# Wider streams for the table products of a graph network, and one affine on another engine

## The chip, the cores and the metric

The kernel runs on one core of one Trainium2 chip. The metric is device time in microseconds for the whole program. Three runs of the kernel before gave 16019.68, 16028.51 and 16035.86 us; the median is 16028.51. One more execution was taken by the hardware profiler.

## The reference

Four graph layers run one after the other on 12500 nodes of 64 features and 212500 edges, each with a residual around it:

```python
h = jnp.maximum(_layernorm(x), 0.0)
x = x + L0(h, src, dst, edge_weight, ...)   # 3 x: h @ W[i], weighted sum over edges, + b, PReLU, (+ h_in), batch norm
h = jnp.maximum(_layernorm(x), 0.0)
x = x + L1(h, edge_index, edge_weight, ...) # 3 x: h @ W.T + b, normalised sum over edges, ReLU; 64 -> 128 -> 128 -> 64
h = jnp.maximum(_layernorm(x), 0.0)
x = x + L2(h, src, dst)                     # degree-normalised sum over edges
h = jnp.maximum(_layernorm(x), 0.0)
x = x + L3(src, dst, h, edge_attr_3, ...)   # attention: h @ W1, h @ W2, h @ W3, an edge MLP, softmax by target
```

In L0 the layers 1 and 2 add `h_in`, the layer's own input after the batch norm of the layer before: `h = gamma * (h - mean) * rsqrt(var + eps) + beta`, which the kernel writes as one affine (scale, bias) of the features.

## The kernel before

The program alternates node stages and gather passes. A node stage (12 of them, table `STAGES`, numbered f = 0 to 11) turns the features of all nodes into a table in DRAM or adds a residual. A gather pass (q = 0 to 7) fetches table rows of the edges' sources and sums them by target. Passes take nearly all of the time; a stage takes 28 to 108 us.

The 12500 nodes are 98 blocks of 128, worked in STEPS = 14 steps of SB = 7 blocks (SC = 896 nodes). A step of a table stage goes over the engines like this:

- VectorE, in stages that begin with a layer norm (f = 0, 4, 8, 10), writes normalised rows (L1061, L1062), two steps ahead.
- TensorE turns them (`turn_nodes`, L1582: seven transposes that read 128 rows).
- ScalarE (`prologue`, L746 to L762) writes the step's features `z` into one of two buffers `zbuf`, features on partitions: a copy of the transposes, a ReLU, or, in stages 1 to 3 ("affine"), the batch norm's affine of `agg` (L754). In stages 1 and 2 it first writes the same affine to `h_in` (L752), to be kept for the next layer's residual.
- TensorE multiplies (`multiply`, L1602): for each of the seven blocks `z` is the stationary operand (64 or 128 rows of features, 128 columns of nodes) and the weights stream as the moving operand, `wo` columns: 64 in stages 0, 1, 2 and 6, 128 in stages 4, 5 and 10. The result lies in PSUM, `prod[h]`, a pair of banks for each of two halves. In float32 each product is two instructions, so a step has 14. Stage 10 has a second product for every block (L1604), 64 columns, into `prod_w1[h]`.
- The rows of `z` are the width of the features: 64 in stages 0, 1, 2, 4 and 10, 128 in stages 5 and 6.
- VectorE takes the product out of PSUM (`finish`: a plain copy L1082 in stages 0 to 2, L1096, L1097 and L1100 in stages 5 and 6, L1086 and L1087 in stage 10) into `stage`, and SyncE stores it to the table.
- In stages 4, 5 and 6 TensorE also turns the finished rows (`turn_table`, L1616) and ScalarE copies them to `agg` (L770).
- GpSimd clears `agg` for the next sums behind ScalarE in stages 0, 1, 2 and 10 (`clear`, L648), and gathers (L652) once the table is stored.

The order is written out by hand: each engine has one queue, and semaphores tie them. `z_ready` counts ScalarE's steps, `z_used` TensorE's, `finished` VectorE's. A product waits for its `z` and for `finished` of two steps before; ScalarE writes `z` of step i + 1 once the product of step i - 1 is done. `bn_done` tells ScalarE that scale and bias of the batch norm (`bn`) are there. `bn_stage` (L1214 to L1229) is VectorE's work ahead of stages 1 to 3 and reads `h_in`.

In the passes TensorE has the window product L1642 and, in passes 1 to 5, the dense product L1658; passes 3 to 6 also run the edge layers (L1236 is VectorE's reciprocal in them).

Of the kernel before, what the change touches and what calls it, by code (L numbers as in the profile page):

```python
# [155 lines left out]
def build(nc, a):  # L156
# [3 lines left out]
    with ctx:  # L160
# [3 lines left out]
        def sem(name):  # L164
            return ctx.enter_context(nc.semaphore(name))
# [27 lines left out]
        guard = sb("guard", [P, 1])  # L193
        iota = sb("iota", [P, P])
        iota_p = sb("iota_p", [P, 1])
        l0_w = sb("l0_w", [D, 3, D])
        l0_b = sb("l0_b", [D, 3])
        l0_gamma = sb("l0_gamma", [D, 3])
        l0_beta = sb("l0_beta", [D, 3])
        l0_prelu = sb("l0_prelu", [D, 3])  # L200
        l1_w1 = sb("l1_w1", [D, 128])
        l1_w2 = sb("l1_w2", [P, 128])
        l1_w3 = sb("l1_w3", [P, 64])
        l1_b = sb("l1_b", [P, 320])
        l3_w = sb("l3_w", [D, 192])
        mlp = sb("mlp", [P, 2, 128])
        mlp_d = sb("mlp_d", [P, 2, 64])
        mlp_b = sb("mlp_b", [P, 2, 3])
# [91 lines left out]
        psum = ctx.enter_context(nc.psum_tensor("psum", [P, 8, 512], F32))  # L300
        flat = psum.rearrange("p b c -> p (b c)")
        prod = [flat[:, 1024 * h:1024 * h + SC] for h in range(2)]
        prod_w1 = [psum[:, 4 + h, 0:SB * 64] for h in range(2)]
        back = flat[:, 2048:2048 + SC]
        turned = flat[:, 3072:3072 + SC]

# [21 lines left out]
        pads_done = sem("pads_done")  # L328
        moved = sem("moved")
        consts = sem("consts")  # L330
        pool_own = sem("pool_own")
        dve_own = sem("dve_own")
        act_own = sem("act_own")
# [10 lines left out]
        w1_stored = [sem("w1_stored0"), sem("w1_stored1")]  # L344
        back_ready = sem("back_ready")
        init_done = sem("init_done")
        zero_done = sem("zero_done")
        idx_ready = sem("idx_ready")
        gathered_s = [sem(f"gathered{k}") for k in range(K)]
# [80 lines left out]
        def _(sp):  # L430

            sp.dma_start(xn[:], a["x"].rearrange("(b p) d -> p b d", p=P)).then_inc(x_loaded, 16)
            small_loads = [
                (l0_w[:], a["l0_w"].rearrange("l i o -> i l o")),
                (l0_b[:], a["l0_b"]), (l0_gamma[:], a["l0_gamma"]), (l0_beta[:], a["l0_beta"]),
                (l0_prelu[:], a["l0_prelu"].partition_broadcast(D)),
                (l1_w1[:], a["l1_w1"]), (l1_w2[:], a["l1_w2"]), (l1_w3[:], a["l1_w3"]),
                (l1_b[:], a["l1_b"].partition_broadcast(P)),
                (l3_w[:, 0:64], a["l3_w2"]), (l3_w[:, 64:128], a["l3_w3"]), (l3_w[:, 128:192], a["l3_w1"]),
                (mlp_d[0:3, 0, :], a["wd1"]), (mlp_d[3:6, 0, :], a["wd1"]),  # L440
# [188 lines left out]
        def _(pool):  # L629
# [15 lines left out]
            def clear(f, width):  # L645
                for i in range(STEPS):
                    pool.wait_ge(z_ready, f * STEPS + i + 1)
                    pool.memset(agg[0:width, i * SC:(i + 1) * SC], 0.0).then_inc(zero_done, 1)  # L648

            def gather(q, x, k):  # L650
# [68 lines left out]
        def _(act):  # L719
# [17 lines left out]
            def prologue(f, m, i, h):  # L737
                name, source, wi, wo, finish = STAGES[f]
                cols = agg[0:wi, bass.ds(i * SC, SC)]
                if f > 0 or not at_start(i, 2):  # L740

                    act.wait_ge(z_used, m - 1)
                z = zbuf[0:wi, h, :]
                if source == "norm":
                    act.wait_ge(h_turned, NORM_STAGES.index(f) * STEPS + i + 1)
                    act.copy(z, turned[0:D]).then_inc(z_ready, 1)  # L746
                elif source == "norm_only":
                    act.wait_ge(h_turned, NORM_STAGES.index(f) * STEPS + i + 1)
                    act.copy(cols, turned[0:D]).then_inc(z_ready, 1)
                elif source == "affine":  # L750
                    if f < 3:
                        act.activation(h_in[:, bass.ds(i * SC, SC)], cols, ACT.Identity, bias=bn[:, 5:6],  # L752
                                       scale=bn[:, 4:5])
                    act.activation(z, cols, ACT.Identity, bias=bn[:, 5:6], scale=bn[:, 4:5]).then_inc(z_ready, 1)  # L754
                elif source == "relu":
                    act.activation(z, cols, ACT.Relu).then_inc(z_ready, 1)
                elif f == len(STAGES) - 1:


                    act.activation(z, cols, ACT.Identity, bias=guard[:]).then_inc(z_ready, 1)  # L760
                else:
                    act.copy(z, cols).then_inc(z_ready, 1)  # L762
# [185 lines left out]
        def _(dve):  # L948
# [116 lines left out]
            def finish(f, i, h):  # L1065
# [18 lines left out]
                    dve.tensor_tensor(rows, hblk[:, h], part_b(deg[:, 1, :]), ALU.mult).then_inc(finished, 1)  # L1084
                elif how == "attention":
                    link(dve.tensor_copy(rows, ps))  # L1086
                    dve.tensor_copy(stage[:, h, SB * 128:SB * 192], prod_w1[h]).then_inc(finished, 1)  # L1087
                elif how in ("gcn", "gcn_first"):
                    at_b = {4: 0, 5: 128, 6: 256}[f]
                    bias = l1_b[:, at_b:at_b + wo].unsqueeze(1).to_broadcast([P, SB, wo])  # L1090
# [29 lines left out]
            def node_stage(f):  # L1120
                name, source, wi, wo, how = STAGES[f]

                stats_too = f + 1 in NORM_STAGES
                each = 2 * (LINKS[how] + (f in NORM_STAGES) + stats_too)

                ahead = 1 if how == "scaled" else 2
                if f in NORM_STAGES:
                    for i in range(ahead):
                        relu_steps(f, i, i)
                for j in own.turns(STEPS // 2, each, tail=1):  # L1130
                    half_of[0] = j
                    for h in range(2):
                        i = 2 * j + h
                        if f in NORM_STAGES and not (isinstance(i, int) and i + ahead >= STEPS):
                            relu_steps(f, i + ahead, (h + ahead) % 2)
                        finish(f, i, h)
                        if stats_too:
                            dve.wait_ge(finished, f * STEPS + i + 1)
                            norm_stats(i)
# [66 lines left out]
            def bn_stage(q):  # L1206

                dve.wait_ge(added, PASS0(q + 1))
                if q in DENSE_PASSES:
                    dve.wait_ge(dense_added, TILE0(q + 1))  # L1210
                for c in range(BN_PARTS):
                    cols = agg[0:D, c * BN_PART:(c + 1) * BN_PART]
                    dve.wait_ge(relu_done, q * BN_PARTS + c + 1)
# [48 lines left out]
                dve.wait_ge(e_stored, 16 * EDGE_TURN0(q) // 2)  # L1262

            link(dve.memset(small[:, 0:1], EPS))
            dve.wait_ge(x_loaded, 16)
            for i in own.turns(STEPS, 1):
                norm_stats(i)
# [291 lines left out]

        @block.tensor  # L1560
        def _(pe):
            WEIGHTS = {0: l0_w[:, 0, :], 1: l0_w[:, 1, :], 2: l0_w[:, 2, :], 4: l1_w1[:], 5: l1_w2[:], 6: l1_w3[:],
                       10: l3_w[:, 0:128]}

            pe.wait_ge(loaded, 16 * N_LOADS)
            pe.wait_ge(consts, 4)
            pe.wait_ge(dve_setup, 1)

            pe.matmul(setup_ps[:, 0:2], blk[:], mlp_b[:, :, 0], start=True, stop=True).then_inc(pe_setup, 1)
# [17 lines left out]
            def multiply(f, i, h):  # L1587
                name, source, wi, wo, how = STAGES[f]
                m = f * STEPS + i
                w = WEIGHTS.get(f)  # L1590
                pe.wait_ge(z_ready, m + 1)
                if f > 0 or not at_start(i, 2):

                    pe.wait_ge(finished, m - 1)
                if how.startswith("add"):
                    settle(pe)
                for b in range(SB):
                    z = zbuf[0:wi, h, b * P:(b + 1) * P]
                    if how.startswith("add"):
                        last = pe.transpose(prod[h][:, b * wo:(b + 1) * wo], z, ident[0:wi, 0:wo])  # L1600
                        continue
                    last = pe.matmul(prod[h][:, b * wo:(b + 1) * wo], z, w, start=True, stop=True)  # L1602
                    if how == "attention":
                        last = pe.matmul(prod_w1[h][:, b * 64:(b + 1) * 64], z, l3_w[:, 128:192], start=True, stop=True)  # L1604
                last.then_inc(z_used, 1)

            def turn_table(f, i, h):
# [366 lines left out]
```

## Time and profile before

| | |
|---|---|
| median of 3 runs | 16028.51 us |
| profiled execution | 16028.67 us, span 16026.8 us |
| TensorE matmul / weight load | 12511.8 us (78%) / 6935.1 us (43%) |
| VectorE, GpSimd, ScalarE | 10490.6, 11438.3, 3016.4 us |
| chain that ended last, by engine | TensorE 53%, VectorE 14%, DMA 11%, issue 11% |
| mean granted TensorE clock | 0.891 |

The profile gives every instruction with its start, length, engine and line. "PE" is TensorE's matmul, "PEld" its weight load, "DVE" VectorE, "ACT" ScalarE, "POOL" GpSimd. The granted clock is the share of TensorE's full 2.4 GHz that the chip allows in a stretch; its two levels here are 1.00 and 0.50 (1.2 GHz). The lengths of single matmuls overlap, as they are pipelined, so a stretch is best divided by its count. The chain is the work that ended last, followed back from the end: each piece was released by the one before it.

### The profile page before, as it was taken

The numbers are of one execution on the slowest core, as the hardware profiler recorded it, in microseconds if no ns is written. First come the engines' busy times: TensorE is split into PE (matmuls) and PEld (weight loads), VectorE is DVE, ScalarE is ACT, GpSimd is POOL, SyncE is SP. The second block draws the span as 40 slices with busy tenths as digits, with TensorE's granted clock in tenths as the row PEclk, the third lists the DMA queues.
The fourth block names the chain that finished last, engine by engine and source line by source line (L and its number), as shares of the span: only waits on it lengthen the run. The fifth ranks groups of instructions, "written<-read, shape, count | busy, mean of one in ns | idle before, by whom it ended". The sixth has DMA issues, their size and how long they took to land.

```text
span 16026.8 us, 281228 instructions
## 1 busy us (share of the span) xinstructions
PE 12511.8 (78%) x54826; PEld 6935.1 (43%) x54826; DVE 10490.6 (65%) x32727; ACT 3016.4 (19%) x4249; POOL 11438.3 (71%) x11204
## 2 busy tenths in 40 slices
PE   5654544468887888788888888886666668999998
PEld 3332333233343334444544453333222226777776
DVE  6655555556565556777676756676555556888888
ACT  0000000010001000333233323332222221222222
POOL 5777777767775777477767767775777774777775
PEclk9999999999987998899899979996555557999998
DMA  7811111146654665577677756664111114566664
GB/s 295 356 17 15 15 15 15 15 115 191 192 166 142 189 187 157 181 237 233 204 224 229 234 174 198 198 200 108 33 33 33 33 33 114 153 153 152 152 153 121
DMA packets 1508304, 2269.60 MB, mean 142 GB/s; under 512 B 728651, under 2 KB 932811, under 8 KB 1488940
## 3 DMA queue, kind: packets, MB, share of 16 engines
q1 hardware_dynamic: 1065744, 1740.76, 33.9%
q0 software_dynamic: 417280, 476.00, 15.0%
q10 hardware_dynamic: 24348, 42.84, 0.8%
q8 instruction: 289, 4.73, 0.1%
q14 instruction: 643, 5.27, 0.1%
HBM read 1926.62 MB, written 331.85 MB: 141 GB/s over the span
## 4 chain that ended last, share of the span: by engine, by line
PE 53%; DVE 14%; DMA 11%; issue 11%; POOL 6%; DVEq 4%; ACT 1%; POOLq 0%; SPq 0%; ACTq 0%
PE psum L1658 16%; PE psum L1642 11%; DMA a_d<-wide 9%; DVE wide L1236 7%; POOL ring L652 6%; PE psum L1818 4%; PE psum L1714 3%; PE psum L1717 3%; PE psum L1844 3%; PE psum L1833 3%; DVEq L1163 2%; PE psum L1721 2%; DVE agg L1160 2%; PE psum L1602 2%; DVE ring L1146 2%
## 5 line engine op out<-in xcount | busy, mean ns | idle before, releaser
L652 POOL DMA_INDIRECT ring<-table,idx x10592 | 10505.9, 992 | 3900.5 <-issue 2888.8
L1642 PE MATMUL psum<-ring 128*64 128x128 f32 (+1 forms) x17856 | 4240.5, 345 | 2621.1 <-issue 1017.6
L1160 DVE TENSOR_TENSOR agg<-psum,agg 64x128 f32 (+1 forms) x10592 | 3001.0, 283 | 3818.1 <-PE psum L1642 3439.3
L1642 PEld LDWEIGHTS psum<-ring 128*64 128x64 f32 (+1 forms) x17856 | 2493.5, 180 | 5085.2 <-issue 3508.1
L1658 PE MATMUL psum<-xn_flat,stage 128*64 128x512 f32 (+3 forms) x8820 | 4070.0, 588 | 8.6 <-DMA xn_flat<-a_d 5.4
L1146 DVE TENSOR_SCALAR ring<-iota,dst_l,weight 128x128 f32<-128x128 f32 x7264 | 2534.9, 350 | 748.6 <-issue 498.9
L1658 PEld LDWEIGHTS psum<-xn_flat,stage 128*64 128x64 f32 (+1 forms) x8820 | 1321.1, 172 | 1353.1 <-issue 1308.2
L1236 DVE RECIPROCAL wide<-wide 128x512 f32<-128x512 f32 x416 | 1389.8, 3341 | 0.7
L726 ACT COPY idx<-src_i 128x16 int32 (+1 forms) x558 | 112.9, 202 | 6662.2 <-PE psum L1642 6608.1
L1721 PE MATMUL psum<-hist_hi,stage 128*128 128x98 bf16 x3344 | 793.6, 243 | 407.2 <-DVE hist_hi L1285 393.8
L677 POOL DMA_INDIRECT a_d<-wide x544 | 880.5, 1619 | 171.7 <-issue 166.6
L1284 DVE TENSOR_SCALAR stage<-iota_b,hist_f 128x128 bf16<-128x128 bf16 x3344 | 894.5, 268 | 0.0
L1285 DVE TENSOR_SCALAR hist_hi<-iota_b,hist_f 128x98 bf16<-128x98 bf16 x3344 | 893.7, 267 | 0.0
L1721 PEld LDWEIGHTS psum<-hist_hi,stage 128*128 128x128 bf16 x3344 | 327.8, 100 | 1276.6 <-DVE hist_hi L1285 772.6
L808 ACT ACT_TABLE_LOAD x416 | 533.7, 1283 | 1065.7 <-DVE wide L1238 1061.6
L1717 PE MATMUL psum<-wide,blk 128*128 128x512 f32 x832 | 550.7, 749 | 43.3 <-ACT wide L798 37.5
L1714 PE MATMUL psum<-wide,mlp 6*128 6x512 f32 (+1 forms) x832 | 577.6, 781 | 2.9 <-ACT wide L808 1.3
L1146 DVE TENSOR_SCALAR ring<-iota,dst_l 128x128 f32<-128x128 f32 x1664 | 461.5, 278 | 144.7 <-PE psum L1642 139.0
L802 ACT ACT_TABLE_LOAD x415 | 532.4, 1283 | 10.2 <-issue 1.6
L808 ACT ACTIVATE wide<-wide,mlp_b 128x512 f32<-128x512 f32 x416 | 338.2, 813 | 988.1 <-DVE wide L1238 985.6
L1844 PE MATMUL psum<-wide 128*64 128x128 f32 x3328 | 494.7, 282 | 0.0
L798 ACT ACTIVATE wide<-psum,centred 128x512 f32<-128x512 f32 x416 | 285.8, 687 | 898.0 <-PE psum L1714 891.7
(249 smaller groups left out, 11778.8 us busy)
## 6 DMA issues: line engine op xcount, KB each, us to landing
xn_flat<-a_d SPq DMA_DIRECT2D x1960, 512.0 KB
a_d<-wide SPq DMA_DIRECT2D x9, 25088.0 KB, 176.1
ring<-table,idx POOLq DMA_INDIRECT x10592
wide<-in_dst_rows SPq DMA_DIRECT2D x208, 512.0 KB
stage<-table SPq DMA_DIRECT2D x490, 128.0 KB
wide<-w_table SPq DMA_DIRECT2D x1664, 32.0 KB
wide<-edge_d SPq DMA_DIRECT2D x208, 256.0 KB
wide<-mask_d SPq DMA_DIRECT2D x416, 128.0 KB
```

The costliest lines, as they stand in the source:

```text
L652: pool.indirect_dma_start(gathered[:, k, 0:PASS_WIDTH[q]], None, table, bass.IndirectOffsetOnAxis(ap=idx[:, x, k:k + 1], axis=0))\
L1146: dve.tensor_scalar(onehot[:, k % ONEHOTS, :], iota[:], dst_l[:, bass.ds(col, 1)], scale, ALU.is_equal, ALU.mult).then_inc(onehot_ready, 1)
L1160: dve.tensor_tensor(to, (window3[k % 2] if q == 7 else window[k % 4])[0:w], to, ALU.add).then_inc(added, 1)
L1236: own.step(dve.reciprocal(e_sd, e_sd))
L1284: dve.tensor_scalar(hist_lo[:, k % HIST_RING, :], iota_b[:], hist_f[:, 0, k:k + 1], None, ALU.is_equal)
L1285: dve.tensor_scalar(hist_hi[:, k % HIST_RING, :], iota_b[:, 0:BLOCKS], hist_f[:, 1, k:k + 1], None, ALU.is_equal).then_inc(hist_ready, 1)
L1642: pe.matmul(window[k % 4][0:w], gathered[:, k, 0:w], onehot[:, k % ONEHOTS, :], start=True, stop=True)\
L1658: last = pe.matmul(dense[x][0:w, 0:cols], t_ring(job % SLOTS, w)[:, j, :], a_ring[:, e % SLOTS, j, 0:cols], start=job == 0 and j == 0, sto ...
L1714: pe.matmul(e_prod, w, x, start=True, stop=True).then_inc(e_mm, 1)
L1717: pe.matmul(e_var, blk[:], e_sq, start=True, stop=True).then_inc(e_mm, 1)
L1721: pe.matmul(hist, hist_lo[:, k % HIST_RING, :], hist_hi[:, k % HIST_RING, :], start=False, stop=False)\
L1844: last = pe.matmul(to, w1_win[:, h * GROUP + k, :], spread[:, 4 * s + j, :], start=False, stop=k == GROUP - 1, skip_group_check=True)
```

## The change

All table products stream 128 columns. Where a table has 64, the weights are read 128 wide: the next layer's weights (stages 0 and 1), or spare columns that VectorE sets to zero at the start (stages 2, 6 and 10's second product). The surplus 64 columns of each block land where the next block's result goes and are overwritten by it; the last block's lie in the bank's unused end. The affine that is kept as `h_in` moves from ScalarE to VectorE, which does it ahead of the `finish` of the same step, and GpSimd's clear and `bn_stage` wait for it too.

```diff
-        l0_w = sb("l0_w", [D, 3, D])
+        l0_w = sb("l0_w", [D, 4, D])
...
-        l1_w3 = sb("l1_w3", [P, 64])
+        l1_w3 = sb("l1_w3", [P, 128])
...
-        l3_w = sb("l3_w", [D, 192])
+        l3_w = sb("l3_w", [D, 256])
...
-        prod_w1 = [psum[:, 4 + h, 0:SB * 64] for h in range(2)]
+        prod_w1 = [psum[:, 4 + h, :] for h in range(2)]
...
                 for i in range(STEPS):
                     pool.wait_ge(z_ready, f * STEPS + i + 1)
+                    if STAGES[f][1] == "affine":
+                        pool.wait_ge(h_kept, (f - 1) * STEPS + i + 1)
                     pool.memset(agg[0:width, i * SC:(i + 1) * SC], 0.0).then_inc(zero_done, 1)
...
                 elif source == "affine":
-                    if f < 3:
-                        act.activation(h_in[:, bass.ds(i * SC, SC)], cols, ACT.Identity, bias=bn[:, 5:6],
-                                       scale=bn[:, 4:5])
                     act.activation(z, cols, ACT.Identity, bias=bn[:, 5:6], scale=bn[:, 4:5]).then_inc(z_ready, 1)
...
-                    dve.tensor_copy(stage[:, h, SB * 128:SB * 192], prod_w1[h]).then_inc(finished, 1)
+                    dve.tensor_copy(stage[:, h, SB * 128:SB * 192], prod_w1[h][:, 0:SB * 64]).then_inc(finished, 1)
...
+                        if source == "affine" and f < 3:
+                            if at_start(i):
+                                dve.wait_ge(bn_done, f)
+                            dve.tensor_scalar(h_in[:, bass.ds(i * SC, SC)], agg[0:wi, bass.ds(i * SC, SC)], bn[:, 4:5],
+                                              bn[:, 5:6], ALU.mult, ALU.add).then_inc(h_kept, 1)
                         finish(f, i, h)
...
                 if q in DENSE_PASSES:
                     dve.wait_ge(dense_added, TILE0(q + 1))
+                    dve.wait_ge(h_kept, q * STEPS)
...
             link(dve.memset(small[:, 0:1], EPS))
+            for spare in (l0_w[:, 3], l3_w[:, 192:256], l1_w3[:, 64:128]):
+                dve.memset(spare, 0.0).then_inc(spare_cleared, 1)
             dve.wait_ge(x_loaded, 16)
...
-            WEIGHTS = {0: l0_w[:, 0, :], 1: l0_w[:, 1, :], 2: l0_w[:, 2, :], 4: l1_w1[:], 5: l1_w2[:], 6: l1_w3[:],
+            WEIGHTS = {**{n: l0_w[:, n:n + 2, :].rearrange("p l o -> p (l o)") for n in range(3)}, 4: l1_w1[:], 5: l1_w2[:], 6: l1_w3[:],
                        10: l3_w[:, 0:128]}
...
-                    last = pe.matmul(prod[h][:, b * wo:(b + 1) * wo], z, w, start=True, stop=True)
+                    last = pe.matmul(prod[h][:, b * wo:b * wo + w.shape[1]], z, w, start=True, stop=True)
                     if how == "attention":
-                        last = pe.matmul(prod_w1[h][:, b * 64:(b + 1) * 64], z, l3_w[:, 128:192], start=True, stop=True)
+                        last = pe.matmul(prod_w1[h][:, b * 64:b * 64 + 128], z, l3_w[:, 128:256], start=True, stop=True)
```

## Rows read from the trace of the kernel before

**Rows 1.** The page, chain that ended last: share of the span by line.
```profile
PE psum L1658 16%; PE psum L1642 11%; DMA a_d<-wide 9%; DVE wide L1236 7%; POOL ring L652 6%; PE psum L1818 4%; PE psum L1714 3%; PE psum L1717 3%; PE psum L1844 3%; PE psum L1833 3%; DVEq L1163 2%; PE psum L1721 2%; DVE agg L1160 2%; PE psum L1602 2%; DVE ring L1146 2%
```

**Rows 2.** Stretches (stages 1, 2, 6, 10): us, PE, PEld, DVE, ACT, POOL busy (xcount), clock, DMA, GB/s.
```profile
3356.00:3399.00 43.00, 42.07 (x196) 41.88 (x196) 8.67 (x14) 28.32 (x28) 11.72 (x14) 1.00 0.31 70
4905.00:4948.00 43.00, 42.07 (x196) 41.88 (x196) 8.40 (x14) 28.59 (x28) 11.72 (x14) 0.50 0.31 69
...
9536.00:9597.00 61.00, 60.17 (x287) 56.91 (x287) 26.23 (x42) 22.54 (x26) 0.00 (x0) 0.50 0.22 49
13305.00:13413.00 108.00, 107.11 (x483) 98.19 (x481) 36.23 (x50) 11.69 (x13) 11.57 (x14) 0.50 0.31 83
```

**Rows 3.** Source L1602 in stage 1, in stage 4: ns min/median/max, first and last start.
```profile
L1602 PE MATMUL psum<-l_w,ring x196: 417/417/472, 3356.3 to 3398.0; 64*128 64x64 f32 x196
...
L1602 PE MATMUL psum<-l_w,ring x196: 272/272/579, 6508.0 to 6558.4; 64*128 64x128 f32 x196
```

**Rows 4.** The chain in order of time, stage 0: start us, us, what.
```profile
77.30 3.18 PE psum L1602 x14
...
82.11 3.18 PE psum L1602 x14
```

**Rows 5.** The chain in order of time, stage 4.
```profile
6508.06 3.29 PE psum L1602 x14
6511.35 1.63 PE psum L1582 x7
...
6516.26 1.68 PE psum L1616 x7
6517.94 1.15 PE psum L1582 x7
6519.10 1.76 PE psum L1602 x14
6520.85 0.92 PE psum L1616 x7
```

**Rows 6.** Stretches of stage 4 and of stage 5, columns as in rows 2.
```profile
6508.00:6512.00 4.00, 4.00 (x19) 3.67 (x19) 0.61 (x1) 0.90 (x1) 0.00 (x0) 0.50 0.00 0
...
6518.00:6519.00 1.00, 1.00 (x7) 0.71 (x5) 1.00 (x2) 0.91 (x1) 0.00 (x0) 0.69 0.00 0
...
8013.00:8016.00 3.00, 2.65 (x12) 2.68 (x13) 0.00 (x0) 1.09 (x2) 0.00 (x0) 0.50 0.00 0
8017.00:8018.00 1.00, 1.00 (x11) 1.00 (x11) 0.97 (x2) 0.67 (x1) 0.00 (x0) 0.97 0.00 0
8020.00:8062.00 42.00, 31.17 (x259) 29.03 (x259) 41.01 (x40) 21.13 (x24) 0.00 (x0) 1.00 0.47 142
```

**Rows 7.** The chain in order of time, stage 6.
```profile
9535.99 6.21 PE psum L1602 x28
9542.19 1.49 PE psum L1616 x7
9543.69 2.88 PE psum L1602 x14
```

**Rows 8.** The chain in order of time, start of stage 1.
```profile
3354.13 1.13 ACT wide L752
3355.26 1.03 ACT ring L754
```

**Rows 9.** Timeline, stage 1, the setup and before pass 7: start us, us, engine, line.
```profile
3361.84 0.84 POOL L648 MEMSET agg<- 64x896 f32 x1 [2.61 <-ACT ring L754]
3362.61 0.62 DVE L1082 COPY stage<-psum 128x448 f32<-128x448 f32 x1 [2.36 <-PE psum L1602]
...
67.82 2.71 POOL L641 MEMSET wide<- 128x3136 f32 x1 [65.69 <-DVE wide L1015]
69.72 1.69 DVE L1020 TENSOR_SCALAR agg<-agg 128x1664 f32<-128x1664 f32 x1
...
13431.68 1.03 DVE L1436 TENSOR_SCALAR weight<-weight 128x1664 f32<-128x1664 f32 x1
```

More of the change, by code:

```diff
@@ L330, in build @@
         consts = sem("consts")
+        spare_cleared = sem("spare_cleared")
         pool_own = sem("pool_own")
@@ L346, in build @@
         init_done = sem("init_done")
+        h_kept = sem("h_kept")
         zero_done = sem("zero_done")
@@ L433, in _ @@
             small_loads = [
-                (l0_w[:], a["l0_w"].rearrange("l i o -> i l o")),
+                (l0_w[:, 0:3], a["l0_w"].rearrange("l i o -> i l o")),
                 (l0_b[:], a["l0_b"]), (l0_gamma[:], a["l0_gamma"]), (l0_beta[:], a["l0_beta"]),
                 (l0_prelu[:], a["l0_prelu"].partition_broadcast(D)),
-                (l1_w1[:], a["l1_w1"]), (l1_w2[:], a["l1_w2"]), (l1_w3[:], a["l1_w3"]),
+                (l1_w1[:], a["l1_w1"]), (l1_w2[:], a["l1_w2"]), (l1_w3[:, 0:64], a["l1_w3"]),
                 (l1_b[:], a["l1_b"].partition_broadcast(P)),
@@ L1566, in _ @@
             pe.wait_ge(consts, 4)
+            pe.wait_ge(spare_cleared, 3)
             pe.wait_ge(dve_setup, 1)
```

## The prediction

> **What bounds the kernel now.** I read the chain of the page first. It belongs to the gather passes: the dense product L1658, the window product L1642, the gathers L652 and the edge layers L1236; the table products of the node stages, L1602, are 2% of it [rows 1]. So the change touches little of 16 ms, and its worth has to be read stage by stage. In the stages, TensorE is the bound. Stage 1 streams 196 instructions of L1602 in 42.07 of 43 us, while VectorE has 8.67 us of work and ScalarE 28.32 [rows 2]. One block of 64 output columns is two instructions of 215 ns (42.07 / 196). The reader is to see next that the number of streamed columns is not what costs these 215 ns. Stage 4 streams 128 columns per instruction and at granted clock 0.50 (the lower level, 1.2 GHz) starts 19 of them in 4.00 us, 210 ns each [rows 6]. What both have in common is the load of the 128-column stationary block, so the 64 extra columns fit beside the next load. At 1.00 (2.4 GHz) the same 14 instructions take 1.76 us instead of 3.29 [rows 5]. Hence the prize is not the columns but the clock: which stages would get to 1.00?
>
> One caution on the clock column. It shows 1.00 for stage 1 and 0.50 for stage 2, although both have the same 42.07 us for the same 196 instructions, and the same durations [rows 2]; the single instruction takes 417 ns in stage 1 and 272 ns in stage 4, whose median falls in its part at 1.00 [rows 3]. I take stages 0 and 1 as running at the lower level, like stage 2.
>
> **Part 1, 128 columns at the lower clock.** The spacing stays, but the last instruction of a step ends later: a product step of 14 takes 3.18 us in stage 0 and 3.29 us at 128 columns in stage 4 before the clock rises [rows 4, 5]. Where transposes queue behind it on TensorE (stages 0 and 10) that is 0.11 us x 14 = 1.5 us each, 3 us lost in all. In stages 1 and 2 the products stream on and only the last end is late, 0.1 us each. The bounds for a step are 0 (it is taken up by the next load, as the equal spacing says) and 0.3. The surplus columns need no further instruction: the next block or the bank's spare end takes them, and VectorE copies what it copied before.
>
> **Part 2, where the clock rises.** The cases to read are stages 4 and 5, which already stream 128 columns. Stage 5 (stationary block of 128 rows) starts at 8013.3 at 0.50 and has 1.00 from about 8017, after 3.7 us of unbroken products; it then keeps 1.00 for 42 us though TensorE is busy for only 31.17 of them [rows 6]. Stage 4 (stationary block of 64 rows) does not rise from its products. From 6508.06 two products of 14 and the transposes L1582 between them run back to back at 0.50, and the level changes between 6518 and 6519, 10.5 us on, after the transposes L1616 of 128 x 128 had followed the second product and L1582 had begun again [rows 5, 6]. The products of stage 4 did not bring the rise and those of stage 5 did; what sets them apart is the 64 rows. Stage 10 agrees: half of its instructions stream 128 columns from 64 rows, and it stays at 0.50 for all 108 us [rows 2].
>
> By that reading the five changed stages fall apart. Stage 6 (128 rows) will be stage 5 with another weight. Stages 1 and 2 (64 rows, products alone) are the first product of stage 4 and stay. Stages 0 and 10 (64 rows, with L1582, 128 rows, between) are stage 4 without its L1616, and I expect them to stay too, with less certainty.
>
> Stage 6 now: two products in 6.21 us, then 12 steps of 1.49 + 2.88 = 4.37 us [rows 7]. After: at the lower level for about 5 us (between the 3.7 of stage 5 and the 10.5 of stage 4), so the first two products end 0.6 us earlier. Then a step is table transposes and product at 1.00: 0.92 + 1.76 = 2.68 us by stage 4's chain [rows 5], or half of 21 instructions x 0.213 = 2.24 us if nothing is lost between; I take 2.5. The stage gives VectorE 26.23 us of work and ScalarE 22.54 [rows 2], 1.9 and 1.6 us for each of its 14 steps, and both fit under 2.5: 0.6 us of cover less the gaps, and if it were gone the step would be VectorE's. So 12 x (4.37 - 2.5) + 0.6 = 23 us gained. Bounds: 12 x 2.13 + 1.2 = 27 with the early rise and the short step; 19 with the rise after 10.5 us and 11 steps of 2.68.
>
> One rule speaks against this. The trace shows the rise of stage 4 in the middle of transposes, and stage 5 keeping 1.00 with a third of its instructions transposes [rows 5, 6]. The Trainium skill, page "TensorE: Matmul & The Clock Gate", Part 4: PE-mode transpose, says that the full clock does not engage for transposes, which do not count as busy work in the same way. By it stage 4's rise would have no cause and stage 6 would keep or regain the lower level; by the rows it does not. Its result is a rival below.
>
> **Part 3, the kept affine moves.** In stages 1 and 2 ScalarE does L752 (1.13 us), then L754 1.03 us later, and the first product waits for L754 [rows 8]. Without L752 it starts 1.03 us earlier, twice: 2 us gained. The later 13 L752 of each stage lay beside products of 3.0 us and give nothing. On VectorE the new operation stands ahead of the copy L1082 (0.62 us) of the same step [rows 9]; its only wait, for bn_done, comes at the first step; behind it in VectorE's queue stands only that copy, which waits for 3 us of product anyway. No row shows this operation. By L1436 (1664 columns in 1.03 us) 896 columns are 0.55 us; by L1082's rate (448 in 0.62) 1.25 us; I take 0.7, as both are in SBUF like L1436. Either way 0.62 + 1.25 = 1.9 is under 3.0 us: cost nil; at a product of 1.76 us it would be 0.1 too much. GpSimd's clear (0.84 us [rows 9]) now waits for it as well, once per step of 3 us, with the gathers waiting only for the stores: nil. The three clears of spare weights run while VectorE waits for x; nil. SyncE's queue is not changed, except that stage 6's stores come every 2.5 us; stage 5 moved 142 GB/s in its stores at 1.00, stage 6 moved 49 [rows 2, 6] and would come to some 85.
>
> **Sum** against the profiled execution, 16028.67 us (span 16026.8; median of the runs 16028.51, so no shift): - 23 - 2 + 3 = - 22 us, 16006.7 us.
>
> **The rivals.**
> A: the 64-row stages with transposes between (0 and 10) rise too, their products and L1582 together bringing what L1616 brought in stage 4. For it: the level changed in stage 4 during just such instructions. Against it: 8 us of the same two kinds before it had not done so [rows 5]. Price: stage 0's step of 4.81 us [rows 4] becomes 0.92 + 1.76 = 2.6, 12 steps of 2.2 = 26 us; stage 10's step of 108 / 14 = 7.7 us [rows 2] becomes the same plus 14 more instructions at 1.76 / 14, 2.6 + 1.7 = 4.3 us, 12.5 steps of 3.4 = 43 us; the 3 us of Part 1 go: 15935 us.
> B: every changed stage rises, rows do not matter. Stages 1 and 2 then have steps of 1.76 instead of 3.0, 12 x 1.24 = 15 us each: 15905 us. Stage 4's first product stands against it.
> C: nothing rises, the transposes hold stage 6 down or it falls back after its first products: 16028.7 + 3 - 2 = 16030 us, with at most 3 us less. The mechanism is that the transposes between the products keep the lower level; stage 5, with the same seven in every step, stands against it. It is also what the rule of the Trainium skill on transposes (above) would make of stage 6.
> D, slower by over 0.2%: VectorE becomes the bound of stages 1 and 2, because the affine and GpSimd's clear hold each other up. A pair of such operations is in the trace: L1020 takes 1.69 us beside the clear L641, where L1436 of the same size takes 1.03 [rows 9]. It decides once affine, wait and copy pass 3.0 us, i.e. an affine of over 2.3 us. Slower by 32 us needs (32 + 22) / 28 = 1.9 us more per step, an affine of 4.2 us, time 16061 us; 1.25 + 0.84 = 2.1 is the most that the rows give. The Trainium skill, page "SBUF — State Buffer", section "SBUF: two separate sides", says that the two engines lock a shared port pair for a whole instruction, and the trace agrees in that pair.
>
> **How the numbers follow.** Forecast (stage 6 alone) 0.62, A in whole or with one of its two stages 0.20, B 0.08, C 0.06, D 0.04. The forecast's own range is 19 to 27 us of gain in stage 6, the 0 to 3 us of Part 1 and the spread of the runs (16019.68 to 16035.86, some 8 us either way): 15992 to 16019. The range for 8 in 10 must reach A and its own spread, and leaves out B, C and D: 15925 to 16022. The bound of 0.2%, about what a measurement of this kernel can tell from no change, is 32 us. Faster: A, B and 0.03 of the forecast, 0.31; within: 0.59 + 0.06 = 0.65; slower: 0.04.
>
> **What would show it.** Stage 6: granted clock 1.00 from about 5 us after its start, product steps of 1.7 us, stage some 23 us shorter. Stages 1 and 2: 0.50 (stage 2's column), 196 instructions in 42 us, first product 1 us after ScalarE's first operation. Stage 10: 0.50, step 7.7 to 7.9. If one of stages 0 and 10 shows 272 ns instructions, my reading of the 64 rows is wrong; if stage 6 stays at 417, that of the transposes. VectorE's new operation: 0.55 to 1.25 us with no one waiting for it. What would make the sum wrong with every stage right is the passes: their clock changes level in places, and a shift of their start moves that by some us.

## The result, and the profile after

| | before | after |
|---|---|---|
| median, on the same chips | 16025.83 us (14 runs, 16011.48 to 16036.68) | 15998.29 us (14 runs, 15987.01 to 16021.61) |
| profiled execution (span) | 16028.67 us (16026.8) | 15993.09 us (15991.3) |

The ratio after / before is 0.9984, 95% interval 0.9977 to 0.9991: 26 us off, between 14 and 37. That is a gain that can be told from none, and smaller than the 0.2% named in the prediction. The forecast was 22 us off.

The time of each node stage that changed, from the start of its first table product to the end of its last (us, from the start and end times of the product's instructions in the traces):

| stage | rows of z | before | after | forecast change | change |
|---|---|---|---|---|---|
| 0 | 64 | 63.9 | 65.3 | +1.5 | +1.4 |
| 1 | 64 | 42.1 | 42.2 | +0.1 | +0.1 |
| 2 | 64 | 42.1 | 42.2 | +0.1 | +0.1 |
| 6 | 128 | 58.7 | 36.3 | -23 | -22.4 |
| 10 | 64 | 105.4 | 106.7 | +1.5 | +1.3 |

The page of after, chain that ended last: the table product, now L1612, no longer has a place among the lines named (in [rows 1] it had 2%). The dense product is now L1668, the window product L1652, the gather L656.

```profile
PE psum L1668 16%; PE psum L1652 10%; DMA a_d<-wide 9%; POOL ring L656 7%; DVE wide L1243 7%; PE psum L1828 4%; PE psum L1724 3%; PE psum L1727 3%; PE psum L1854 3%; PE psum L1843 3%; PE psum L1731 2%; DVEq L1169 2%; DVE agg L1166 2%; PE psum L1892 2%; DVE ring L1152 1%
```

The stretches of after that answer to [rows 2]: stages 1 and 2, the start and the rest of stage 6, stage 10. Columns: from:to and length, busy us (xcount) of PE, PEld, DVE, ACT and POOL, granted clock, DMA share, GB/s.

```profile
3353.00:3396.00 43.00, 42.18 (x196) 41.88 (x196) 17.02 (x27) 14.97 (x15) 11.72 (x14) 1.00 0.31 70
4910.00:4953.00 43.00, 42.18 (x196) 41.88 (x196) 16.85 (x28) 15.27 (x15) 11.72 (x14) 0.50 0.31 69
9527.00:9532.00 5.00, 4.19 (x23) 4.22 (x24) 0.80 (x2) 2.38 (x3) 0.00 (x0) 0.59 0.00 0
9532.00:9564.00 32.00, 29.88 (x260) 28.62 (x260) 23.48 (x38) 20.28 (x24) 0.00 (x0) 1.00 0.38 87
13267.00:13376.00 109.00, 108.55 (x483) 98.03 (x481) 35.82 (x50) 11.69 (x13) 11.63 (x14) 0.50 0.30 82
```

Stage 6 is the one that rose. Its first five microseconds are at 0.59 on average, the rest at 1.00, and the 260 instructions of that rest (products and table transposes) take 32 us. Stages 2 and 10 stand at 0.50 as before. Stages 1 and 2 are the same stretch again: 196 instructions in 42.18 us instead of 42.07; what changed in them is that ScalarE has 14.97 us of work instead of 28.32 and VectorE 17.02 instead of 8.67, and that brings the stage nothing.

The source line of the product, in stages 0, 1, 6 and 10 of after (ns min/median/max, first and last start, shapes) answers to [rows 3]:

```profile
L1612 PE MATMUL psum<-l_w,ring x196: 417/417/580, 77.5 to 142.4; 64*128 64x128 f32 x196
...
L1612 PE MATMUL psum<-l_w,ring x196: 417/417/579, 3353.3 to 3395.0; 64*128 64x128 f32 x196
...
L1612 PE MATMUL psum<-l_w,ring x196: 275/275/552, 9527.8 to 9563.8; 128*128 128x128 f32 x196
...
L1612 PE MATMUL psum<-l_w,ring x196: 417/417/579, 13268.4 to 13374.7; 64*128 64x128 f32 x196
```

All four stream 128 columns. The one whose stationary block has 128 rows has a median of 275 ns, the three with 64 rows have 417: the lower level, in stages 0 and 1 too, where no granted clock below 1.00 is shown.

The chain in order of time (start us, us, what), stage 0 of after and then parts of stage 6:

```profile
77.55 3.28 PE psum L1612 x14
80.83 1.63 PE psum L1592 x7
82.46 3.28 PE psum L1612 x14
...
9527.81 3.34 PE psum L1612 x14
...
9535.14 4.14 DMA table<-stage
...
9541.77 0.93 PE psum L1626 x7
9542.69 1.56 PE psum L1612 x14
9544.25 0.76 PE psum L1626 x7
9545.02 1.59 PE psum L1612 x14
```

Stage 0's step went from 4.81 us [rows 4] to 3.28 + 1.63 = 4.91. Stage 6's went from 4.37 [rows 7] to 0.76 + 1.59 = 2.35 in one step and 0.93 + 1.56 = 2.49 in another. The line between is new: at this pace the first store, 4.14 us from issue to landing, holds VectorE up, and one step takes 3.50 us (product starts at 9539.03 and 9542.53).

Part 3 at the start of stage 1, timeline of after, answers to [rows 8]:

```profile
3352.09 2.16 ACT L755 ACTIVATE ring<-agg,bn 64x896 f32<-64x896 f32 x2 [0.78 <-DVE bn L1236]
3352.09 0.74 DVE L1140 TENSOR_SCALAR wide<-agg,bn 64x896 f32<-64x896 f32 x1
3353.27 0.93 PEld L1612 LDWEIGHTS psum<-l_w,ring 64*128 64x128 f32 x4 [39.20 <-ACT ring L755]
```

The affine now starts on both engines at once, and the first product comes 1.18 us after that start. The new line's source view, and who waited for it:

```profile
L1140 DVE TENSOR_SCALAR wide<-agg,bn x28: 729/729/740, 3352.1 to 4950.3; - x20, 64x896 f32<-64x896 f32 x8
...
  POOL agg L652: 59.5, 26
```

0.73 us each. Only GpSimd's clear, now L652, waits for it, and the gathers behind the clears wait for the stores anyway: stage 1 is not longer for it.

The stages account for 22.4 - 1.4 - 1.3 - 0.2 = 19.5 us, less 0.4 that stage 5 took more (45.5 to 45.9 with unchanged code), of the 35.5 us between the two profiled spans. The other 16 lie outside them, and about 2 of these are the first products of stages 1 and 2. The rest is how the passes came out in these two executions: between the last product of stage 5 and the first of stage 6 lie 1477.1 us before and 1462.8 after, and over the nine traces of this study that same stretch takes 1452.9 to 1477.1 us, with unchanged pass code. The stretch from stage 1 to stage 2 takes 1500.9 to 1515.1, before lies at 1507.2 and after at 1515.1. So one pair of profiles can't show a change of a few microseconds. The stages' own times can: in the four traces whose stages 0, 1, 2 and 10 have the changed form (after, `e2_not6`, `e5_probe` and `e6_affine_act` below) these agree to 0.1 us.

### The profile page after: what moved, and what is told of

Its sections match the earlier page's. It is cut to its first block, busy times and chain, and to the rows that moved or that the text cites. A ratio compares the mean times of both kernels' runs of the same rounds, so it can differ in the third digit from the quotient of the medians.

```text
span 15991.3 us, 281279 instructions
## 1 busy us (share of the span) xinstructions
PE 12478.0 (78%) x54826; PEld 6910.7 (43%) x54826; DVE 10517.3 (66%) x32758; ACT 2988.0 (19%) x4221; POOL 11441.4 (72%) x11204
## 4 chain that ended last, share of the span: by engine, by line
PE 52%; DVE 14%; issue 11%; DMA 11%; POOL 7%; DVEq 3%; ACT 1%; POOLq 1%; SPq 0%; ACTq 0%
PE psum L1668 16%; PE psum L1652 10%; DMA a_d<-wide 9%; POOL ring L656 7%; DVE wide L1243 7%; PE psum L1828 4%; PE psum L1724 3%; PE psum L1727 3%; PE psum L1854 3%; PE psum L1843 3%; PE psum L1731 2%; DVEq L1169 2%; DVE agg L1166 2%; PE psum L1892 2%; DVE ring L1152 1%
## 5 line engine op out<-in xcount | busy, mean ns | idle before, releaser
L656 POOL DMA_INDIRECT ring<-table,idx x10592 | 10509.1, 992 | 3859.3 <-issue 2915.5
L1652 PE MATMUL psum<-ring 128*64 128x128 f32 (+1 forms) x17856 | 4241.4, 345 | 2619.7 <-issue 1023.3
L1652 PEld LDWEIGHTS psum<-ring 128*64 128x64 f32 (+1 forms) x17856 | 2494.5, 180 | 5073.0 <-issue 3483.0
L1668 PE MATMUL psum<-xn_flat,stage 128*64 128x512 f32 (+3 forms) x8820 | 4055.9, 586 | 9.0 <-DMA xn_flat<-a_d 6.0
L1668 PEld LDWEIGHTS psum<-xn_flat,stage 128*64 128x64 f32 (+1 forms) x8820 | 1320.5, 172 | 1351.5 <-issue 1306.9
```

The lines of the kernel that those rows point to most:

```text
L656: pool.indirect_dma_start(gathered[:, k, 0:PASS_WIDTH[q]], None, table, bass.IndirectOffsetOnAxis(ap=idx[:, x, k:k + 1], axis=0))\
L1652: pe.matmul(window[k % 4][0:w], gathered[:, k, 0:w], onehot[:, k % ONEHOTS, :], start=True, stop=True)\
L1668: last = pe.matmul(dense[x][0:w, 0:cols], t_ring(job % SLOTS, w)[:, j, :], a_ring[:, e % SLOTS, j, 0:cols], start=job == 0 and j == 0, sto ...
```

## The experiments

All runs are of variants of the two kernels. The question behind them: was it the 64 rows that kept stages 0, 1, 2 and 10 down, and is each part worth what it was given?

### The products read 128 rows everywhere, and the same with the affine back on ScalarE

`e3_rows128` is the changed kernel, with its weights for stages 0, 1, 2, 4 and 10 allocated on 128 partitions, rows 64 to 127 zero, and the upper half of the two `z` buffers cleared once. The sums are the same: the zero rows of the weights take out whatever stands in rows 64 to 127 of `z`, which is zero in stage 0 and later what the passes left in the same buffer.

```diff
-        l0_w = sb("l0_w", [D, 4, D])
+        l0_w = sb("l0_w", [P, 4, D])
...
-            for spare in (l0_w[:, 3], l3_w[:, 192:256], l1_w3[:, 64:128]):
+            for spare in (l0_w[0:D, 3], l3_w[0:D, 192:256], l1_w3[:, 64:128], l0_w[D:P], l1_w1[D:P], l3_w[D:P], ring[D:P, 0:2 * SC]):
...
+                    z = zbuf[:, h, b * P:(b + 1) * P]
                     last = pe.matmul(prod[h][:, b * wo:b * wo + w.shape[1]], z, w, start=True, stop=True)
```

> The changed kernel with one more edit: the products of stages 0, 1, 2, 4 and 10 read 128 rows instead of 64. The weights' rows 64 to 127 are zero, so the result is the same; streamed columns and instruction counts do not change. Theory (the 64 rows kept the lower clock): granted clock 1.00 within some 5 to 10 us in stages 0, 1, 2 and 10, matmuls of about 272 ns; steps of 2.6 us in stage 0 (from 4.9), 1.8 in stages 1 and 2 (from 3.0), 4.3 in stage 10 (from 7.8); about 26 + 15 + 15 + 43 + 4 = 100 us below the changed kernel, near 15895 us. Rival (the rise in stage 6 came from its table transposes, or from something else that stages 0, 1, 2 and 10 lack, and rows do not matter): these stages stay at 0.50 with 417 ns matmuls, time within 10 us of the changed kernel, near 15998 us.

`e4_rows128_affine_act` is the same kernel with the kept affine back on ScalarE and the two waits for it on GpSimd and VectorE taken out with it.

```diff
                 elif source == "affine":
+                    if f < 3:
+                        act.activation(h_in[:, bass.ds(i * SC, SC)], cols, ACT.Identity, bias=bn[:, 5:6],
+                                       scale=bn[:, 4:5])
                     act.activation(z, cols, ACT.Identity, bias=bn[:, 5:6], scale=bn[:, 4:5]).then_inc(z_ready, 1)
```

> The kernel with 128 rows, but the kept affine back on ScalarE. Theory: at the full clock a product step is about 1.76 us and ScalarE's two operations take 2.1 us a step, so stages 1 and 2 become ScalarE's: some 4 to 5 us longer each, and their first product 1.03 us later: 10 to 12 us above the kernel with 128 rows. Rival (the stores or VectorE bound these stages at the full clock anyway): only the 2 us of the first product are lost.

Measured: `e3_rows128` 15856.37 us (4 runs, 15844.48 to 15864.89), ratio to the kernel before, run beside it (16032.68 us), 0.9888 [0.9871, 0.9904]. `e4_rows128_affine_act` 15873.28 us (4 runs), ratio 0.9903 [0.9887, 0.9920]. `e3_rows128` is the fastest kernel of the study, 176 us under the kernel before by medians.

Its stretches: stage 0, stage 1 around its rise and after it, stage 10 after its rise; columns as above.

```profile
77.00:110.00 33.00, 32.70 (x281) 31.95 (x279) 21.18 (x35) 11.80 (x14) 10.90 (x13) 1.00 0.37 85
3324.00:3331.00 7.00, 6.85 (x42) 6.85 (x42) 2.54 (x4) 3.39 (x4) 1.67 (x2) 0.67 0.14 33
3331.00:3349.00 18.00, 17.91 (x156) 17.65 (x155) 13.07 (x21) 11.45 (x11) 9.21 (x11) 1.00 0.63 142
13200.00:13248.00 48.00, 47.48 (x427) 47.29 (x426) 33.61 (x46) 9.89 (x11) 9.62 (x12) 1.00 0.65 178
```

Its chain in stage 0:

```profile
85.06 1.56 PE psum L1613 x14
86.63 0.90 PE psum L1592 x7
87.53 1.56 PE psum L1613 x14
```

Stage 0's step is 1.56 + 0.90 = 2.46 us where the changed kernel has 4.91, with the same columns, the same transposes and the same waits. Stage 0 takes 32.9 us instead of 65.3, stage 1 24.8 and stage 2 24.2 instead of 42.2, stage 10 54.9 instead of 106.7. That the number of rows decides, for products of 128 columns, is shown: nothing else in their shapes changed. The expectation, 15895 us, was 39 us too high; its prices per stage are taken up below.

Against the kernel before, the stages save 31.0 + 17.3 + 17.9 + 3.6 (stage 4) + 22.5 + 50.5 = 143 us, less 0.6 in stage 5; by the ratio the kernel saves 180, with 154 to 207 in the interval. The two profiled spans differ by 163.7 us, of which 21 lie between the stages: the stretch ahead of stage 6 gains 23.4 (1477.1 to 1453.7 us, again near the ends of its spread) and the others are about balanced. With the 2 us of the first products the stages explain some 144 us, less than the interval's low end, so about 10 us or more of the gain come from outside of them. No run shows where they come from.

With the affine on ScalarE, stages 1 and 2 take 30.8 and 31.3 us, 6.0 and 7.1 more, and their first products come 1.0 us later each: 15 us, where 10 to 12 were expected. The medians differ by 17. The stretch in stage 1 and the timeline of `e4_rows128_affine_act`:

```profile
3331.00:3356.00 25.00, 21.67 (x168) 19.43 (x167) 6.94 (x12) 22.85 (x23) 9.75 (x12) 1.00 0.46 103
```

```profile
3332.76 1.13 ACT L754 ACTIVATE wide<-agg,bn  x1
3332.82 1.64 PEld L1608 LDWEIGHTS psum<-l_w,ring 128*128 128x128 f32 x14 [0.41 <-issue]
3332.82 1.82 PE L1608 MATMUL psum<-l_w,ring 128*128 128x128 f32 x14 [0.22 <-ACT ring L756]
...
3333.80 1.12 ACT L756 ACTIVATE ring<-agg,bn 64x896 f32 x1
...
3335.05 0.37 PE L1608 MATMUL psum<-l_w,ring 128*128 128x128 f32 x1 [0.40 <-ACT ring L756]
```

ScalarE is busy for 22.85 of 25 us, and each product waits for its second operation (L756): the step is 3335.05 - 3332.82 = 2.23 us, where `e3_rows128` has 18.00 / 156 x 14 = 1.6 in its stretch above. The expectation had taken 1.76 for it, which is why it fell short. So the move is worth 15 us once these stages run at 1.00, and 2 us while they don't.

### Only stage 6 changed, and all but stage 6

`e1_only6` is the kernel before with nothing but stage 6's product widened; `e2_not6` is the changed kernel with stage 6's product at 64 columns.

```diff
-        l1_w3 = sb("l1_w3", [P, 64])
+        l1_w3 = sb("l1_w3", [P, 128])
...
+            dve.memset(l1_w3[:, 64:128], 0.0).then_inc(spare_cleared, 1)
...
-                    last = pe.matmul(prod[h][:, b * wo:(b + 1) * wo], z, w, start=True, stop=True)
+                    last = pe.matmul(prod[h][:, b * wo:b * wo + w.shape[1]], z, w, start=True, stop=True)
```

```diff
-            WEIGHTS = {..., 5: l1_w2[:], 6: l1_w3[:],
+            WEIGHTS = {..., 5: l1_w2[:], 6: l1_w3[:, 0:64],
```

> The kernel before with one part of the change: stage 6 alone streams 128 columns, all else as it was, the kept affine on ScalarE too. Theory (all of the gain beyond 2 us is stage 6's clock): stage 6 at 1.00 after about 5 us, 36 us long instead of 59; 22 to 23 us below the kernel before, ratio about 0.9986. Rival (the wide streams of the other stages or the moved affine carry part of the measured 27 us): at most 12 us below.

> The changed kernel with stage 6 back at 64 columns. Theory: stage 6 stays at 0.50 and is 59 us long; stages 0 and 10 are 1.5 us longer each than before the change, stages 1 and 2 begin 1 us earlier: within 3 us of the kernel before, ratio 0.9999 to 1.0001. Rival: 10 us or more below the kernel before.

Measured beside the same runs of the kernel before (16027.97 us, 21 runs): `e1_only6` 16003.01 us (11 runs), ratio 0.9982 [0.9973, 0.9991], 29 us off, between 14 and 43; `e2_not6` 16019.01 us (11 runs), ratio 0.9996 [0.9987, 1.0005], which is not told from no change. Stage 6 takes 35.9 us in the first and 58.7 in the second. Its stretch in each, the first of `e1_only6`, the second of `e2_not6`:

```profile
9532.00:9568.00 36.00, 34.25 (x284) 32.97 (x285) 24.48 (x40) 21.70 (x25) 0.00 (x0) 0.96 0.34 77
```

```profile
9528.00:9586.00 58.00, 58.00 (x280) 55.38 (x280) 24.36 (x39) 21.54 (x25) 0.00 (x0) 0.50 0.23 52
```

The whole gain that can be measured is stage 6's. For the other edits together the sum said 3 - 2 = 1 us lost; the medians say 9 gained, the interval reaches from 21 gained to 8 lost and has both in it. In its stages stand the same +1.4, +0.1, +0.1 and +1.3 us as in the changed kernel.

### The affine back on ScalarE in the changed kernel

`e6_affine_act` is the changed kernel with the edit of `e4_rows128_affine_act`.

> The changed kernel with the kept affine back on ScalarE. Theory: in stages 1 and 2 the first product starts 1.03 us later after the batch norm, and the 196 instructions take the same 42.2 us, as ScalarE's two operations of 2.1 us fit under a step of 3.0: 2 us in all, not to be seen in one time (the runs differ by 20 us), but in the trace. Rival: the 42.2 us get longer by over 1 us a stage.

Measured in one execution: 15997.29 us. Timeline at the start of stage 1, and stage 1's stretch:

```profile
3351.20 1.13 ACT L754 ACTIVATE wide<-agg,bn 64x896 f32<-64x896 f32 x1 [0.78 <-DVE bn L1231]
3352.24 1.12 ACT L756 ACTIVATE ring<-agg,bn 64x896 f32<-64x896 f32 x1
...
3353.41 0.79 PE L1607 MATMUL psum<-l_w,ring 64*128 64x128 f32 x2 [40.00 <-ACT ring L756]
```

```profile
3353.00:3396.00 43.00, 42.18 (x196) 41.89 (x196) 8.49 (x14) 28.38 (x28) 11.72 (x14) 1.00 0.31 70
```

The first product comes 3353.41 - 3351.20 = 2.21 us after ScalarE's start, against 1.18 in the changed kernel: 1.03 us, as forecast. The 196 instructions take 42.18 us with either engine, so the other 13 of each stage are worth nothing. The single time can't show 2 us.

### Streams of TensorE alone, between the statistics and the stage

`e5_probe` is the changed kernel with idle time of TensorE filled, once the sums of the pass before are in: 60 float32 transposes of 128 x 128 ahead of stage 1, 50 products of 128 columns from 64 rows ahead of stage 2, and the same 50 from 128 rows ahead of stage 3 (two instructions each). They write a bank that nobody reads.

```diff
+            def probe(q):
+                pe.wait_ge(added, PASS0(q + 1))
+                for n in range(60 if q == 0 else 50):
+                    if q == 0:
+                        pe.transpose(psum[:, 7, 0:P], ident[:], ident[:])
+                    else:
+                        rows = D if q == 1 else P
+                        pe.matmul(psum[:, 7, 0:P], ident[0:rows, :], ident[0:rows, :], start=True, stop=True)
...
```

> The changed kernel with extra work for TensorE alone, while it would sit idle in the batch norm ahead of stages 1, 2 and 3; the results go to an unused part of PSUM. Ahead of stage 1: 60 transposes of 128 x 128; ahead of stage 2: 50 products (100 instructions) of 128 columns from 64 rows; ahead of stage 3: the same from 128 rows. Theory (rows decide, transposes count like other work of 128 rows): 1.00 during the transposes and during the last stream, 0.50 throughout the 64-row stream of 21 us. Rival by the rule of the Trainium skill (TensorE: Matmul & The Clock Gate, Part 4: PE-mode transpose): 0.50 throughout the transposes. Rival (rows do not matter): 1.00 in the 64-row stream too. The time itself should not change by more than 5 us, as the gaps are 35 to 45 us long, unless a stage that begins soon after profits.

Measured: 16008.92 us in one execution. The source lines of the two kinds, products in the order of time:

```profile
L1778 PE MATMUL psum<-ident x60: 272/273/473, 3313.2 to 3321.9; 128*128 128x128 f32 x60
...
L1781 PE MATMUL psum<-ident x100: 418/418/578, 4855.3 to 4876.6; 64*128 64x128 f32 x100
...
L1781 PE MATMUL psum<-ident x100: 274/275/580, 6415.5 to 6429.0; 128*128 128x128 f32 x100
```

And the stretches: the transposes in their first part and after the rise, all products of 64 rows, and those of 128 rows before and after the rise:

```profile
3313.50:3317.50 4.00, 4.00 (x20) 4.00 (x19) 2.39 (x3) 3.79 (x4) 0.00 (x0) 1.00 0.00 0
3318.00:3324.00 6.00, 4.17 (x39) 3.93 (x36) 5.93 (x13) 5.92 (x5) 0.00 (x0) 1.00 0.01 3
4855.00:4877.00 22.00, 21.70 (x100) 21.40 (x100) 18.82 (x31) 15.18 (x12) 0.00 (x0) 0.50 0.00 1
6415.00:6420.00 5.00, 4.72 (x23) 4.56 (x23) 2.40 (x6) 3.62 (x4) 0.00 (x0) 0.50 0.99 202
6421.00:6429.00 8.00, 8.00 (x75) 8.00 (x73) 7.90 (x14) 5.60 (x5) 0.00 (x0) 1.00 0.01 2
```

As instructions, the two streams of products differ in their rows alone; they stand ahead of different stages. The one of 64 rows is busy without a gap for over 21 us and has 0.50 to its end. The one of 128 rows starts at 6415.5 at 0.50 and has 1.00 from 6420.5. The transposes, which read 128 rows, do the same: 20 of them take 4.00 us at first, 200 ns each, and 39 take 4.17 later, 107 ns each. The clock's record sets in at 3317.8 with 1.00, 4.6 us after the first.

### 128 rows, but 64 columns

`e7_rows128_cols64` is `e3_rows128` with 64 columns in stages 0, 1 and 2 and in stage 10's second product.

```diff
-            WEIGHTS = {**{n: l0_w[:, n:n + 2, :].rearrange("p l o -> p (l o)") for n in range(3)}, ...
+            WEIGHTS = {**{n: l0_w[:, n, :] for n in range(3)}, ...
...
-                        last = pe.matmul(prod_w1[h][:, b * 64:b * 64 + 128], z, l3_w[:, 128:256], start=True, stop=True)
+                        last = pe.matmul(prod_w1[h][:, b * 64:b * 64 + 64], z, l3_w[:, 128:192], start=True, stop=True)
```

> The kernel with 128 rows, but stages 0, 1 and 2 and the second product of stage 10 stream 64 columns as before the change. Theory (rows and columns are both needed): stages 0, 1 and 2 stay at 0.50, steps of 4.8 and 3.0 us; stage 10, with half its products at 128 columns, could go either way and I expect 1.00. Rival (rows alone decide and the wide stream is not needed): stages 0, 1 and 2 at 1.00; steps shorter than 2.2 us in stages 1 and 2.

Measured: 15924.64 us in one execution. Product in stage 0, the chain there, and the stretch of stage 10:

```profile
L1613 PE MATMUL psum<-l_w,ring x196: 314/421/421, 76.7 to 134.8; 128*128 128x64 f32 x196
```

```profile
76.92 2.88 PE psum L1613 x14
79.80 1.49 PE psum L1592 x7
```

```profile
13262.00:13308.00 46.00, 46.00 (x421) 46.00 (x421) 32.60 (x45) 9.89 (x11) 9.30 (x11) 1.00 0.66 180
```

Stages 1 and 2 take 42.1 us each, as in the kernel before. So the rows alone don't bring the rise either: stages 0, 1 and 2, whose products are all 64 wide here, had it only with 128 rows and 128 columns together. Stage 10, where every second product is 64 wide, rose and took 54.4 us: there the widening of the second product brings nothing once the rows are full. And stage 0, at the lower level all through, still takes 58.6 us instead of 63.9. Its step is 2.88 + 1.49 = 4.37 us, exactly stage 6's of before [rows 7], instead of 3.18 + 1.63 = 4.81 [rows 4].

The timeline shows what goes with these 0.44 us. Loads and products of one group of 14 in stage 0, the first pair from the kernel before, the second from `e7_rows128_cols64`:

```profile
82.04 3.06 PEld L1602 LDWEIGHTS psum<-l_w,ring 64*128 64x128 f32 x14 [0.38 <-issue]
82.04 3.25 PE L1602 MATMUL psum<-l_w,ring 64*128 64x64 f32 x14
...
85.25 3.11 PEld L1613 LDWEIGHTS psum<-l_w,ring 128*128 128x128 f32 x14
85.46 3.09 PE L1613 MATMUL psum<-l_w,ring 128*128 128x64 f32 x14
```

With 64 rows the first stationary load behind the transposes starts only with its own product. With 128 rows it starts 0.21 us ahead of it, beside the last transpose. In stages 1 and 2, where no transposes stand between the products, 64 and 128 rows take the same 42.1 us.

## The prediction, point by point

**What bounds it.** The reading that the 64 extra columns fit beside the next stationary load holds: 42.18 us for 196 instructions instead of 42.07, and 3.28 us for a step of 14 instead of 3.18. That it is the stationary load which sets the 215 ns was argued, and no run varied it. One of the supports was misread: the 19 instructions in 4.00 us of stage 4 [rows 6] are 14 products and 5 of the transposes behind them. The reading that stages 0 and 1 run at the lower level, against the clock column, holds too: 417 ns per product in both of them after, 275 in stage 6. The clock's record of the changed kernel begins behind stage 1, and ahead of a record's first entry the column shows 1.00. In `e3_rows128` the record begins with stage 0's rise at 79.1, and its page shows some 0.50 for most of pass 0, where that of after has 0.9, though the two passes differ by 4 us of 3215. So the faster of the two kernels has the lower mean clock, 0.796 against 0.894, only because more of it is recorded.

**Part 1.** +0.11 us per step was forecast in stages 0 and 10, +0.10 measured (4.81 to 4.91), +1.4 and +1.3 us per stage. The amount was right, its place in stages 0, 1 and 2 was not. The prediction let the last instruction of a step end later; it takes 417 ns in both kernels. It is the first one behind a pause or the transposes that got longer, 472 ns [rows 3] to 579, and the second starts 375 ns behind it instead of 268. In stages 1 and 2 that happens once, at the start, hence the 0.1 us. In stage 10, whose first product was 128 wide already, the 375 ns stand in both kernels, and there the 0.11 us do come behind the last product, from its start to that of the next step's first 2.30 us before and 2.41 after.

**Part 2.** The step on which all rested was that the products of 64 rows don't bring the rise and those of 128 rows do, read from two stages that differ in more than that. It held in all five stages, and `e5_probe` shows it with two streams of one and the same instruction, from 64 and from 128 rows. In stage 6 the sizes came out thus: the rise at 9531.1, 3.3 us after the first product, where 5 was taken (3.7 was the near end); steps of 2.33 to 2.69 us where 2.5 was taken. Not foreseen was the wait for the first store, one step of 3.50. An early rise and a late step cancel, 22.4 us against 23.

**The rule on transposes.** In stage 6 of after, TensorE turns rows between all products and the clock stays at 1.00 for 32 us. In `e5_probe`, 60 transposes with nothing between them brought the rise. The Trainium skill, page "TensorE: Matmul & The Clock Gate", Part 4: PE-mode transpose, says that the full clock does not engage for transposes; for float32 transposes of 128 x 128 the measurement says otherwise, and it decides. Rival C goes with it: stage 6 is at 36.3 us, not 58.7.

**Part 3.** First product 1.03 us earlier, the affine 0.73 us where 0.7 was taken, and no stage longer. The wait that it adds to GpSimd's clear was named and costs nothing: 59.5 us of waiting in 26 places, with nobody behind it. Rival D needed an affine of 4.2 us.

**The rivals' prices** were somewhat low. If all stages had risen, the prediction gave 26 us to stage 0, 15 each to stages 1 and 2 and 43 to stage 10. `e3_rows128` has them rise and gives 31.0, 17.3, 17.9 and 50.5, against the kernel before. Not all of that belongs to the rivals, whose products would still read 64 rows. In stages 0 and 10 the change between blocks of 64 and of 128 rows would stay: 1.76 + 0.92 = 2.68 us for product and transposes in stage 4 at 1.00 [rows 5], against 2.33 to 2.47 in stage 0 of `e3_rows128`, 0.2 to 0.3 us per step or some 4 us per stage. As an estimate from these rows the two stages were worth 27 and 47 us to the rivals, and A would have come to 16028.67 - 27 - 22.4 - 47 - 2 = 15930 us, just inside the range, B to 15895. What made the prices low was the product step, 1.76 us where `e3_rows128` has 1.6 in stage 1, and in stage 0 the rise, which came 2.3 us after the first product, where two of the 14 steps had been left at the lower level. The prediction had no term for the change between 64 and 128 rows, though its own rows 4 and 7 show the same two operations at 4.81 and at 4.37 us.

**The sum.** 22 us were forecast, 26 were measured, between 14 and 37. The two parts that can be read in the stages themselves, 19.5 us, and the first products, 2, make 21.5. Whether the 4 us between that and the measured ratio are more than its uncertainty stays open: the passes' own spread, 24 us in one stretch, hides it.

## What to carry to other kernels

Divide a stretch by its count before believing that fewer columns are cheaper: where something other than the columns sets the spacing, as the stationary load is taken to do here, a product of 64 columns costs what one of 128 does, and only the clock is left to win. Then look at how full the array is in both directions: here, apart from stage 4 with its two sets of transposes per step, neither products of 128 columns from 64 rows nor products of 64 columns from 128 rows left the lower level. Filling the missing rows of the weights with zeros, at the price of four clears at the start, took the gain from 26 to 180 us, of which the stages explain 144. An engine's work beside the product is worth moving only at the pace that the stage will have: the same affine was worth 2 us at 3.0 us per step and 15 us at 1.6.

## What was not expected of the hardware

- 100 float32 instructions of 128 columns from 64 rows, without a gap, stayed at 0.50 for 21 us; 100 of 128 rows had 1.00 after 5.0 us, and 60 transposes of 128 x 128 after 4.6 us.
- Changing between stationary blocks of 64 and of 128 rows costs time of its own: transposes and product take 4.81 us per step with 64-row products and 4.37 with 128-row products of the same width, both at the lower level, 0.44 us for two changes. With 64-row products the first stationary load behind the transposes starts with its own product, with 128-row products 0.21 us ahead of it.
- Whether the 64-row products of stage 4 reach 1.00 early is not steady. In the six traces with this stage as it was (before, after, `e1_only6`, `e2_not6`, `e5_probe`, `e6_affine_act`) it takes 50.6 to 56.4 us; with 128 rows, in the other three, 46.7 to 47.0.
- The granted clock is shown as 1.00 until its first recorded change, which in the changed kernel comes 3.4 ms into the program. The product's duration tells the level there: 417 ns or 275.
